# Two-bank masked maxima, one shared bank for side work and transposes, and a load that is issued earlier in a slot

**Trace summary.** How to read it: one execution, slowest core, us unless ns; L and a number is a source line. 1 busy time by engine, 2 the same in 40 slices (tenths; PEclk the granted TensorE clock), 3 DMA queues, 4 the chain that set the end, 5 groups by cost and what they waited for, 6 DMA issues and landing times.

```text
span 671.0 us, 14234 instructions
## 1 busy us (share of the span) xinstructions
PE 569.9 (85%) x5186; PEld 238.5 (36%) x5186; DVE 486.8 (73%) x1652; ACT 399.0 (59%) x913; POOL 247.0 (37%) x424
## 2 busy tenths in 40 slices
PE   4003799799999999999689999999679999999975
PEld 2001333233333443443223443443223444334334
DVE  3672988688888877878558877778558878888213
ACT  3010167467677668667456668668456667676851
POOL 6253484122212245585302245585302233212123
PEclk9555989799999999999979999999979999999995
DMA  8421222010101001120201011130201011100001
GB/s 178 122 96 72 61 61 72 28 47 2 46 10 40 14 34 33 47 80 30 82 13 71 13 62 33 62 91 26 82 18 71 10 64 34 68 8 2 3 1 31
DMA packets 17845, 32.15 MB, mean 48 GB/s; under 512 B 1744, under 2 KB 12656, under 8 KB 16048
## 3 DMA queue, kind: packets, MB, share of 16 engines
q1 hardware_dynamic: 16992, 30.41, 14.1%
q10 hardware_dynamic: 784, 0.84, 0.6%
HBM read 19.32 MB, written 7.34 MB: 40 GB/s over the span
## 4 chain that ended last, share of the span: by engine, by line
PE 69%; DMA 11%; DVE 8%; ACT 7%; SPq 2%; issue 2%; POOL 1%; ACTq 0%; DVEq 0%
PE bank L951 23%; PE bank L998 20%; PE bank L1006 15%; DMA qg<-top_partsT 5%; ACT probs L668 4%; PE bank L878 3%; PE bank L929 2%; DVE masked L848 2%; PE bank L872 2%; DMA rot<-rot 2%; PE bank L914 2%; DMA kg<-scratch_k 2%; DVE top_lo L853 2%; DMA scratch_q<-qk_parts 1%; ACT xn L595 1%
## 5 line engine op out<-in xcount | busy, mean ns | idle before, releaser
L668 ACT ACTIVATE probs<-bank 128x512 f32<-128x512 f32 (+3 forms) x768 | 337.8, 491 | 178.7 <-PE bank L998 176.1
L848 DVE CUSTOM_DVE_ANT_0 masked<-bank,causal 128x256 bf16<-128x256 f32 (+3 forms) x512 | 228.4, 485 | 99.5 <-PE bank L1006 97.8
L1006 PE MATMUL bank<-kg,qg 125*128 125x512 bf16 (+3 forms) x768 | 247.0, 335 | 48.9 <-DMA kg<-scratch_k 44.3
L998 PE MATMUL bank<-qg,kg 128*128 128x512 bf16 (+3 forms) x768 | 244.8, 334 | 27.5 <-DMA qg<-top_partsT 24.1
L951 PE MATMUL bank<-probs,vg 128*32 128x256 f32 (+3 forms) x3072 | 204.8, 339 | 3.4 <-ACT ctxT L638 1.1
L561 POOL TENSOR_SCALAR_AFFINE_SELECT probs<-probs 128x512 f32<-128x512 f32 x128 | 81.3, 635 | 289.6 <-ACT probs L668 289.6
L853 DVE TENSOR_REDUCE top_lo<-bank 128x1 f32<-128x512 f32 x256 | 163.5, 683 | 28.9 <-PE bank L1006 28.8
L998 PEld LDWEIGHTS bank<-qg,kg 128*128 128x128 bf16 x768 | 72.3, 98 | 166.3 <-ACT probs L668 105.9
L1006 PEld LDWEIGHTS bank<-kg,qg 125*128 125x128 bf16 x768 | 76.0, 99 | 90.4 <-issue 48.8
L951 PEld LDWEIGHTS bank<-probs,vg 128*32 128x32 f32 x3072 | 60.7, 108 | 126.6 <-issue 96.8
L848 DVE DVE_READ_ACCUMULATOR2_ANT top<- 128x1 f32 x512 | 41.6, 81 | 0.0
(11 more groups left out here) (65 smaller groups left out, 364.6 us busy)
## 6 DMA issues: line engine op xcount, KB each, us to landing
qg<-scratch_q SPq DMA_DIRECT2D x16, 576.0 KB
kg<-scratch_k SPq DMA_DIRECT2D x24, 192.0 KB
rot<-rot SPq DMA_DIRECT2D x32, 128.0 KB, 2.4
scratch_k<-qk_parts SPq DMA_DIRECT2D x8, 384.0 KB, 2.6
scratch_q<-qk_parts SPq DMA_DIRECT2D x8, 384.0 KB, 2.8
turn<-in_tables SPq DMA_DIRECT2D x4, 512.0 KB
qg<-top_partsT SPq DMA_DIRECT2D x128, 3.0 KB
kg<-scratch_k SPq DMA_DIRECT2D x24, 48.0 KB
```

The costliest lines, as they stand in the source:

```text
L668: nc.scalar.activation(probs[u % P_RING][:, j, 0:width(t)], bank[score_bank(e)[0]][:, 0:width(t)], ACT.Exp, scale=SCALE).then_inc(exp_done, 1)
L848: nc.vector.tensor_tensor_reduce(masked[:, m % M_RING, 0:w], bank[MAX_BANK + m % M_RING][:, 0:w], causal[:, CHUNK - w:CHUNK], 1.0, LOWEST, ...
L998: nc.tensor.matmul(bank[sbank][:, 0:w], kg[k][:, jk, P * kt:P * (kt + 1)], qg[k][:, j, q0:q0 + w], start=True, stop=True).then_inc(scores, 1)
L1006: nc.tensor.matmul(bank[MAX_BANK + m % M_RING][:, 0:mw], qg[k1][0:MAX_ROW, j, P * T:P * (T + 1)], kg[k1][0:MAX_ROW, jk, key:key + mw], sta ...
```

**Timings so far.**

- median of 3 runs: 674.34 us
- the profiled execution's span: 671.0 us
- TensorE busy: 569.9 us, 85%
- VectorE busy: 486.8 us, 73%
- ScalarE busy: 399.0 us, 59%
- GpSimd busy: 247.0 us, 37%
- masked maxima, L848: x512, 485 ns mean
- unmasked maxima, L853: x256, 683 ns mean
- exponentials, L668: x768, 491 ns mean
- copy of the parts, L775, 12x512: 403 ns mean (260 to 560 us)

**Computes.**

```python
x = x + attn_a(layernorm(x))   # rotary, 16 query heads on 4 key heads, causal softmax
x = x + ffn(layernorm(x))      # x @ int4(kernel) + bias + (x @ a) @ b
x = x + attn_b(layernorm(x))   # rotary, 16 heads, causal softmax, sum + 1e-8
x = x + ffn(layernorm(x))

scores = einsum('bhqd,bhkd->bhqk', q, k) / sqrt(HD)
scores = where(causal, scores, -inf)
attn = softmax(scores)
ctx = einsum('bhqk,bhkd->bhqd', attn, v)
```

**Modification.**

- The row of keys of a query tile in the upper half of the sequence lies in two neighbouring PSUM banks, and one masked operation takes the maximum over both (up to 1024 columns); the unmasked reductions and the merge of the two maxima are gone. The ring of maxima has 4 banks in place of 3, and the transposes share the bank of the side work.
- The copy of the transposed parts is ScalarE's in place of VectorE's.
- What follows a side product on ScalarE, and the addition to x on VectorE, is done at the end of the product's own step; steps of the side work are placed anew.
- The load of group N+2 is issued at step 2 of slot N, except for groups 8 and 12 (step 8 as before); the sending of the max rows moves from steps 2 and 9 to 1 and 8.
- In the first layer the addition of a zero to the sums is left out. The ring of exponentials has 3 buffers in place of 4.

```diff
-M_RING = 3
-P_RING = 4
+M_RING = 4
+P_RING = 3
-MAX_STEPS = [(7, CHUNK, 4 * P, True), (4, 0, CHUNK, False), (5, 0, CHUNK, False), (6, 0, CHUNK, False),
-             (7, 0, CHUNK, False), (6, CHUNK, 3 * P, True), (5, CHUNK, 2 * P, True), (4, CHUNK, P, True),
-             (3, 0, 4 * P, True), (2, 0, 3 * P, True), (1, 0, 2 * P, True), (0, 0, P, True)]
+MAX_STEPS = [[(KT - 1 - t // 2, 2 * (t % 2) + j // 2, CHUNK * (j % 2), CHUNK if j % 2 == 0 else CHUNK - P * (t // 2))
+              for j in range(J)] for t in range(KT)]
+MAX_STEPS += [[(CT - 1 - t, j, 0, P * (CT - t)) for j in range(J)] for t in range(CT)]
+UNITS = [[(MAX_STEPS[t][j][0], MAX_STEPS[t][j][1], j, j + 1, CHUNK + MAX_STEPS[t][j + 1][3]) for j in (0, 2)]
+         if t < KT else [(*MAX_STEPS[t][j][:2], j, j, MAX_STEPS[t][j][3]) for j in range(J)] for t in range(NSTEP)]
-    place_side(GPB * (_b + 1), 0, 1, _first, (0, 1, 5, 6), (10, 11, 12, 15))
-    place_side(GPB * (_b + 1), 0, 1, _second, (7, 8, 13, 14), (18, 19, 20, 22))
-    place_side(GPL + GPB * (_b + 1), 1, None, _first, (0, 1, 6, 8), ())
-    place_side(GPL + GPB * (_b + 1), 1, None, _second, (5, 7, 11, 12) if _b == 0 else (4, 5, 9, 10), ())
+    place_side(GPB * (_b + 1), 0, 1, _first, (0, 2, 6, 7), (12, 14, 16, 17))
+    place_side(GPB * (_b + 1), 0, 1, _second, (4, 5, 9, 11), (18, 19, 21, 23))
+    place_side(GPL + GPB * (_b + 1), 1, None, _first, (0, 2, 6, 7) if _b == 0 else (0, 1, 6, 8), ())
+    place_side(GPL + GPB * (_b + 1), 1, None, _second, (4, 5, 9, 11) if _b == 0 else (4, 5, 9, 10), ())
+PARTS_AT, CTX_AT = (8, 1), (10, 3)
+LOAD_AT = (2, 8)
...
-                    if t == 2 and 0 <= N < GROUPS:
+                    if t == PARTS_AT[1] and 0 <= N < GROUPS:
                         send_max_rows(N, 0)
-                    if t == 8 and 0 <= N < GROUPS - 2:
+                    if 0 <= N < GROUPS - 2 and t == LOAD_AT[N + 2 in (GPL, GPL + GPB)]:
                         load(N + 2)
-                    if t == 9 and N + 1 < GROUPS:
+                    if t == PARTS_AT[0] and N + 1 < GROUPS:
                         send_max_rows(N + 1, 1)
...
@@ ScalarE, side(u, j) @@
-                if j != 1:
+                if j != J - 1:
                     return
-                kind, l, i = SIDE.get(u - 1, (None, None, None))
+                kind, l, i = SIDE.get(u, (None, None, None))
...
-                for ago, action in ((7, round_part0), (9, round_part1)):
+                for ago, action in ((6, round_part0), (8, round_part1)):
...
@@ VectorE @@
+                            T, head, first, last, w = UNITS[t][q]
+                            m = (u + NSTEP) * J + first
+                            at = CHUNK * (m % M_RING)
+                            dve.wait_ge(max_scores, (u + NSTEP) * J + last + 1)
+                            nc.vector.tensor_tensor_reduce(
+                                masked[:, at:at + w], max_banks[:, at:at + w], causal[:, SEQ - w:SEQ], 1.0, LOWEST,
+                                ALU.add, ALU.max, top[(N + 1) % BUFS][:, T, head:head + 1]).then_inc(max_done, 1)
-                    if t == 7 and N + 1 < GROUPS:
-                        k = (N + 1) % BUFS
-                        dve.wait_ge(max_done, (N + 1) * PER + (t + 1) * J)
-                        nc.vector.tensor_tensor(top[k][:, CT:KT, :], top[k][:, CT:KT, :], top_lo[k][:, CT:KT, :], ALU.max) \
-                            .then_inc(top_done, 1)
...
@@ TensorE @@
-                            if m >= M_RING:
-                                pe.wait_ge(max_done, m - M_RING + 1)
+                            if m >= M_RING:
+                                pe.wait_ge(max_done, units_with(m - M_RING))
```

More of the change, by code:

```diff
@@ L86 @@
 C_STEPS = (range(KT, NSTEP), range(0, KT))
-MAX_STEPS = [(7, CHUNK, 4 * P, True), (4, 0, CHUNK, False), (5, 0, CHUNK, False), (6, 0, CHUNK, False),
-             (7, 0, CHUNK, False), (6, CHUNK, 3 * P, True), (5, CHUNK, 2 * P, True), (4, CHUNK, P, True),
-             (3, 0, 4 * P, True), (2, 0, 3 * P, True), (1, 0, 2 * P, True), (0, 0, P, True)]
+MAX_STEPS = [[(KT - 1 - t // 2, 2 * (t % 2) + j // 2, CHUNK * (j % 2), CHUNK if j % 2 == 0 else CHUNK - P * (t // 2))
[3 more added lines that the diff above has]
+         if t < KT else [(*MAX_STEPS[t][j][:2], j, j, MAX_STEPS[t][j][3]) for j in range(J)] for t in range(NSTEP)]
+UNITS_BEFORE = [sum(len(units) for units in UNITS[:t]) for t in range(NSTEP + 1)]
+PER_UNITS = UNITS_BEFORE[NSTEP]
 PER = NSTEP * J
@@ L97, with units_with @@
 PLACE = {1: 1, 0: 2, 3: 3, 2: 4}
+def units_with(m):
+    G, n = divmod(m, PER)
+    t, j = divmod(n, J)
+    return G * PER_UNITS + UNITS_BEFORE[t] + (j // 2 if t < KT else j) + 1
 def width(t):
@@ L140 @@
     _first, _second = PER_BATCH * _b + 1, PER_BATCH * _b
-    place_side(GPB * (_b + 1), 0, 1, _first, (0, 1, 5, 6), (10, 11, 12, 15))
-    place_side(GPB * (_b + 1), 0, 1, _second, (7, 8, 13, 14), (18, 19, 20, 22))
-    place_side(GPL + GPB * (_b + 1), 1, None, _first, (0, 1, 6, 8), ())
-    place_side(GPL + GPB * (_b + 1), 1, None, _second, (5, 7, 11, 12) if _b == 0 else (4, 5, 9, 10), ())
+    place_side(GPB * (_b + 1), 0, 1, _first, (0, 2, 6, 7), (12, 14, 16, 17))
[4 more added lines that the diff above has]
+LOAD_AT = (2, 8)
+assert not any(u % NSTEP in PARTS_AT + CTX_AT for u in SIDE if u >= 0 and u < GROUPS * NSTEP)
 QUANTISE = NSTEP
@@ L189, in hybrid @@
         ident16 = sb("ident16", [P, P], BF16)
-        causal = sb("causal", [P, CHUNK])
+        causal = sb("causal", [P, SEQ])
         minus_half = sb("minus_half", [P, CT])
@@ L204, in hybrid @@
         top = [sb(f"top{k}", [P, KT, J]) for k in range(BUFS)]
-        top_lo = [sb(f"top_lo{k}", [P, KT, J]) for k in range(BUFS)]
-        masked = sb("masked", [P, M_RING, CHUNK], BF16)
+        masked = sb("masked", [P, M_RING * CHUNK], BF16)
         rest = sb("rest", [P, 2, CT, J])
@@ L213, in hybrid @@
         attn = sb("attn", [P, KT, BATCH * DIM])
-        bank = [ctx.enter_context(nc.psum_tensor(f"bank{i}", [P, CHUNK], F32)) for i in range(8)]
-        MAX_BANK, S_BANK, O_BANK, X_BANK, T_BANK = 0, M_RING, 5, 6, 7
-        assert S_RING == 2 and J % S_RING == 0
+        max_banks = ctx.enter_context(nc.psum_tensor("max_banks", [P, M_RING * CHUNK], F32))
+        bank = [max_banks[:, CHUNK * i:CHUNK * (i + 1)] for i in range(M_RING)]
+        bank += [ctx.enter_context(nc.psum_tensor(f"bank{i}", [P, CHUNK], F32)) for i in range(M_RING, 8)]
+        MAX_BANK, S_BANK, O_BANK, X_BANK = 0, M_RING, 6, 7
+        assert PER % S_RING == 0 and PER % M_RING == 0
         HEAD_BANK = {"q": (0, 1), "k": (2, 3), "v": (4, 5), "ln_T": (6, 7)}
@@ L254, in hybrid @@
         vg_ready = sem("vg_ready")
-        max_scores, max_done, top_done, top_step = sem("max_scores"), sem("max_done"), sem("top_done"), sem("top_step")
+        max_scores, max_done, top_step = sem("max_scores"), sem("max_done"), sem("top_step")
         parts_done, parts_psum, partsT_done = sem("parts_done"), sem("parts_psum"), sem("partsT_done")
@@ L287, in score_bank @@
             ring = S_RING + M_RING
-            return (S_BANK, S_BANK + 1, *range(MAX_BANK, S_BANK))[n % ring], (e - S_RING if n < S_RING else e - ring)
+            return (*range(S_BANK, O_BANK), *range(MAX_BANK, S_BANK))[n % ring], (e - S_RING if n < S_RING else e - ring)
         def group(G):
@@ L476, in _ @@
             pool.wait_ge(const_step, 3)
-            nc.gpsimd.affine_select(out=causal[:, CHUNK - P:CHUNK], in_=causal[:, CHUNK - P:CHUNK], compare_op=ALU.is_ge,
+            nc.gpsimd.affine_select(out=causal[:, SEQ - P:SEQ], in_=causal[:, SEQ - P:SEQ], compare_op=ALU.is_ge,
                                     fill=LOWEST, base=0, pattern=[[-1, P]], channel_multiplier=1).then_inc(consts_ready, 1)
@@ L523, in split_max @@
                 steps = 3 * (halves(G, c) - 1)
[L524 to L527, removed]
+                pool.wait_ge(max_done, G * PER_UNITS + UNITS_BEFORE[NSTEP if c == 0 else KT])
                 nc.gpsimd.tensor_copy(top_parts[c][:, :, :, 0], t).then_inc(top_step, 1)
@@ L621, in side @@
                     act.wait_ge(attnT_psum, posted(l, i))
-                    nc.scalar.copy(xnT[:, i, :], bank[side_bank(u - 1)][:, :]).then_inc(attnT_done, 1)
+                    nc.scalar.copy(xnT[:, i, :], bank[side_bank(u)][:, :]).then_inc(attnT_done, 1)
                 if kind == "ffn_ln_T":
-                    copy_xnT(2 * l + 1, i, side_bank(u - 1))
+                    copy_xnT(2 * l + 1, i, side_bank(u))
                 if kind == "ln_T":
                     copy_xnT(2 * l, i, X_BANK)
-                for ago, action in ((7, round_part0), (9, round_part1)):
+                for ago, action in ((6, round_part0), (8, round_part1)):
                     kind, l, i = SIDE.get(u - ago, (None, None, None))
@@ L630, in side, with copy_parts @@
                         action(l, i, QK.index(kind))
+            def copy_parts(G, c):
+                act.wait_ge(parts_psum, halves(G, c))
+                if G > 0:
```

(84 more changed lines are left out.)

**Outcome.** The edit cost 3.7% of the run time.

The changed kernel takes 698.01 us (median of 4 runs, 696.6 to 699.12), beside 673.05 us for the kernel before in the same measurement: a ratio of 1.0373, 95% interval 1.0341 to 1.0406. It is slower by 25 us. The profiled execution has a span of 695.5 us, 24.5 us above the one of before.

A forecast was written before the change was run, and what follows sets the result against it. TensorE was taken to bound every slot of twelve steps. The sum 674.3 - 3 + 4.6 + 1 - 0.5 = 676.4 us, less 1 or 2 for shorter evacuations, gave 675 us, range 668 to 681 us.

The forecast's parts named there:

- a small gain: Slots with side work: shorter evacuations may give back 1 or 2 us, taking the sum of 676.4 us to 675.
- the new places: Projection of q moves from step 20 to 21, its last part a step later: two boundaries wait longer, +4.6 us together.
- TensorE bounds the slots, and less work for VectorE does not shorten them: Steady slots: TensorE busy 30.89 of 31.00 us; VectorE, with 4.3 us of room, loses 2 to 3 us without shortening them.
- The copy moved to ScalarE, counted among the savings: Two small copies leave VectorE for ScalarE, part of an estimated 2 to 3 us a slot taken from VectorE.
- The slot before the first, -3 us: There VectorE leads: fewer maxima, no merge and a copy no longer behind maxima save about 3 us, once.
- The two layer boundaries, +2.3 us each: Last part of q's projection comes one step later, so the two boundaries wait some 2.3 us longer each.
- The early load removes no wait that the trace shows: Load issued from step 2 in slots other than the two excepted: no visible wait removed, no term in the sum.
- The shared bank, 1 us: Side work sharing one bank with the transposes may cost 1 us.
- The strongest way to slower, 683 us: ScalarE waits in-step for side products, delaying exponentials: some fifty uses lose 0.15 us each, beside longer waits; slower's chance 0.30.

**Why the prediction was wrong.**

The forecast was 675 us, no change, and the kernel takes 698.01 us beside 673.05 us. What failed is the sum behind it: it took the follow-up (what ScalarE and VectorE do with a side product) in the product's own step as free or as a small gain, the copy on ScalarE as a saving, the shared bank as 1 us and the new places as 4.6 us. They measured about 9.7, 4.9, 6.5 and 8.6 us.

**The main cause.** TensorE has almost no slack: in the kernel before it was busy for 30.89 of 31.00 us between 186 and 217 us, so a new wait in its order of work lengthens the time. With the follow-up moved alone its waits for exponentials grew by 4.7 us and the time by 6.8 us; with the bank shared its waits for that bank grew by 6.8 us and the time by 6.5 us. The change added such waits by handing over sooner and in tighter order. Starting from the kernel before, the steps were measured one upon another as ratios to it:

| what is changed | ratio | step |
|---|---|---|
| new places of the side work | 1.0128 | +8.6 us |
| and transposes in the side work's bank | 1.0225 | +6.5 us |
| and two-bank maxima, 4-bank ring, load at step 2, the smaller items | 1.0157 | -4.6 us |
| and the parts copy on ScalarE | 1.0229 | +4.9 us |
| and the follow-up in the product's own step: the whole change | 1.0373 | +9.7 us |

Each step is a difference of ratios times 673 us, and each ratio is known to about 0.4 points, so the sizes are rough; the traces bear out the four losses by the waits, or, for the parts copy, by the length of a slot. The largest two are the follow-up and the new places, and their order is within the noise. The follow-up put alone into the kernel before took 680.27 us in place of 673.47 us, and TensorE's waits for exponentials rose from 2.6 to 7.3 us: ScalarE waited 20.8 us in 24 places for side products, where it had waited for none, while the next step's exponentials stood behind it. The Trainium skill, page "PSUM — Partial Sum Buffer", section "Engine vs sequencer instructions", says that the queues of ScalarE and VectorE are strictly first in, first out. The trace agrees: with the follow-up moved alone, ScalarE stood 0.88 us before one evacuation, and the exponential behind it kept TensorE waiting for 0.68 us.

**TensorE bounds the slots, and less work for VectorE does not shorten them: right.** VectorE's busy time in 31 us fell from 26.65 to 24.28 us and no slot without side work became shorter. With the parts copy back on VectorE, and the follow-up a step later, the slot was 31.1 us with 24.78 us of VectorE, as long as before.

**The copy moved to ScalarE, counted among the savings: wrong in sign.** I looked at the engine that it leaves and not at the one that it joins. It takes 0.57 us on ScalarE (0.40 us on VectorE), twice a slot, once just ahead of the context copy and of the exponentials that TensorE awaits. A slot without side work went from 31.04 to 31.49 us, and to 31.07 us with the copy put back on VectorE, which saved 4.9 us.

**The slot before the first, -3 us: wrong.** The first score did come sooner, at 88.2 us in place of 89.7 us, so half of the gain exists. Then TensorE waited 5.2 us for one exponential: ScalarE stood at a rounding copy of q and k whose input came late, through a swap issued after the max rows and three steps of GpSimd. The first context copy was 4.6 us later than before (120.15 and 115.55 us). All runs with the two-bank maxima and the rows sent a step sooner have this loss (119.7 to 120.6 us), also with the follow-up later, the copy on VectorE or the load at step 8; the runs without them do not (114.9 to 116.1 us). What in them makes it was not separated.

**The two layer boundaries, +2.3 us each: nearly right, but not all that the places cost.** The longest wait for max rows grew from 9.8 to 11.6 us, by 1.8, and the other from 9.6 to 11.2 us, by 1.6; some 0.4 us of each later figure is a product whose record this trace lacks, and in the run with the follow-up later and the copy on VectorE, whose trace has every record, they are 11.3 and 11.0 us. With the new places alone they grew, too, a fourth such wait of 2.8 us appeared, and TensorE waited 3.8 us in three places for the attention output. The forecast had neither of these two, and the places took 8.6 us in place of 4.6.

**The early load removes no wait that the trace shows: wrong.** The kernel before had three waits for the max rows, and I explained two. The third, at the start of slot 1, was the same thing: a load put in the queue just ahead of the rows. With the load at step 2 it is gone; with the load back at step 8 it is 4.3 us and the kernel takes 703.12 us, a ratio of 1.0426 in place of 1.0373. So the early load is the one part of the change that is seen to pay: some 3.6 us by the ratios, 6.6 us by the spans of the profiled executions, since the clock was at 0.55 just behind the wait and at 1.00 without it.

**The shared bank, 1 us: mis-sized by six.** Places alone took 682.81 us, places with the shared bank 689.13 us. TensorE's waits for VectorE's reading of the context grew from 3.8 to 10.6 us, and all that came on top is at side products that need the bank and not the data. The forecast gave no working for its 1 us. Each step of 2.6 us has one user of the bank, but VectorE reads the context at the end of the step in which the next user, on TensorE, is already due. The same page of the Trainium skill, section "PSUM bank collisions raise a hardware error", has the rule to guard PSUM by bank and not by address; this is why sharing makes such a wait necessary, though no run here tried to do without it.

**The strongest way to slower, 683 us: the right mechanism, too small.** It named ScalarE's wait for the side product in its own step at 0.15 us for each of some fifty uses, 7.5 us. Alone it measured 6.8 us, and 9.7 us in the whole change. So the mechanism was named, and the forecast still left it out of its sum; the 683 us are short of 698 us mainly by what the copy, the bank and the places cost beyond their terms. I gave it as the exception where it was the rule, because I counted only the sum of ScalarE's work (21.74 of 31 us) and not the order in which TensorE needs its results: two banks of scores mean that the third score waits for the first exponential.

What stays open is the worth of the two-bank maxima alone. The step that holds them is -4.6 us, and the early load alone accounts for 3.6 to 6.6 us of it, so these runs do not tell even the sign of the rest.

**What to carry to other kernels.**

Where one engine is busy for all but a per cent of the time, ask of each moved instruction which result that engine will wait for behind it, and not how much busy time the other engines have left: two copies of 0.57 us on an engine that was 70% busy cost 0.45 us a slot. A lag of half a step between a product and its evacuation is a buffer; taking it out, or taking away the second PSUM bank, puts two engines in lock step. If several waits stand in one row of the profile, explain each of them, since the unexplained one may be what the change removes. And count the records before comparing busy times: 62 missing matmuls looked like 0.84 us of lost work in a slot that was 0.45 us longer.

**What the runs showed of the hardware.**

One masked maximum on VectorE ran over two neighbouring PSUM banks in one instruction: 1220 ns for 1024 columns, 1091 ns for 896 and 687 ns for 512, beside 683 ns for a plain reduction of 512. The kernel before took the same 1024 columns in two instructions, 683 ns unmasked and 687 ns masked, so the joint one saves 683 + 687 - 1220 = 150 ns a pair.

A copy of 12 partitions by 512 columns of bf16 from PSUM took 571 ns on ScalarE and 403 ns on VectorE: with 12 partitions it is as long as a copy of 128 partitions by 512 columns of float32 on ScalarE (569 to 674 ns).

Max rows of 3 KB landed 13.0 us after their issue when four large loads had been issued ahead of them on the same queue. The same rows caused no wait at the start of slot 1 once the load had been issued some 13 us earlier (102.20 us in place of 115.69 us).
